# Decoder layer on eight cores: self-attention scores from 32-row float32 products in four row groups, residual and masks put into PSUM early

## The chip, the cores and the metric

One Trainium2 chip, all eight cores. Each core computes one batch element of the layer; the weights are the same on every core and there is no traffic between cores. The metric is the device time of one execution in microseconds, taken on the slowest core. Several executions of a kernel give a median.

## What is computed

A decoder layer of three sublayers, each followed by a layer norm without gain (post-norm). Per core x is 128 tokens by 512 features, and so is the context.

```python
x = _layernorm(x + self_attention(x))      # 32 heads of 16, 8 key/value heads, RoPE, causal mask
x = _layernorm(x + cross_attention(x, ctx))# 32 heads of 128, 4 key/value heads, keys = context and x (256)
x = _layernorm(x + ffn(x))                 # base 512x512 + bias, and 2 of 8 LoRA experts of rank 16

# self-attention
q = apply_rope(x @ Wq); k = apply_rope(x @ Wk); v = x @ Wv
scores = einsum('bhqd,bhkd->bhqk', q, k_h) / sqrt(16)      # k_h: each key head serves 4 query heads
scores = where(causal, finfo.min, scores)
ctx = einsum('bhqk,bhkd->bhqd', softmax(scores), v_h)
return ctx @ Wo
```

## The kernel before

All work of a core is one hand-ordered program per engine: TensorE, VectorE, ScalarE, GpSimd and the sync queue each run a list of instructions, and semaphores (`wait_ge`, `then_inc`) order them against each other. An engine takes its list in order, so a wait holds up all that stands behind it in the list.

**Self-attention** runs in eight waves, one for each key head with its four query heads. The sync queue brings x transposed (`xt`), wkv, the RoPE table, wq in four parts, the context, x (`xin`), and then the cross-attention weights as blocks n = 0, 1, 2, ... of 1 MB through four `raw` buffers. TensorE warms up with ten unread products (`WARM_START`), makes K and V (`project_kv`) and q in two halves (`project_q`) in plain float32. VectorE applies RoPE from PSUM and then splits q and k into a high float32r part and a low rest: `qpad` and `kpad` hold for each head 64 columns, of which are high, low, high and zero (`SLOT`). TensorE transposes these padded blocks, 16 for q and 8 for k (`transpose_q`, `transpose_k`), ScalarE copies them to `qt` and `kt` (`queries_scaled`, `keys_in_blocks`; VectorE has zeroed the other half of `kt`), and `scores(w)` adds for each wave a mask matmul (bf16 identity times mask) and two float32r matmuls of 128 rows, in one of three PSUM banks. VectorE takes the negated row maxima (`negated_maximum`), ScalarE the exponentials (`exponentials`), TensorE transposes the four probability blocks (`transpose_probs`), ScalarE copies them (`probs_copy`). For each pair of waves, chunk c, `weigh_values(c)` makes row sums and weighted values in column groups of 32 (`by_quadrant`), VectorE normalises (`attn_normalized`), `project_out(c)` multiplies by Wo into `WO_ACC`, to which `add_x` has added x by an identity matmul. Then VectorE runs layer norm (L989 on).

**Cross-attention** uses split products: each operand is a float32r high part and a low rest, three matmuls for each product (`passes`, all at line L373). A weight piece (128 x 512, a quarter of a block) needs its high part, `wh`, by ScalarE (`weights_high`, L710), by VectorE (`weight_high`, L970; six pieces, between the maxima) or by GpSimd (four pieces), and then its low part `wl` by GpSimd (L338, 72 in all). TensorE projects context keys and values (`project_keys(0)`, `project_values(0)`) while attention ends and layer norm runs; two key chunks stand between `project_out(1)` and `weigh_values(3)`. After layer norm it transposes x1 (`transpose_x1`), ScalarE and VectorE split it, and `project_keys(1)`, `project_queries(0)` and so on follow. Sixteen steps (two heads each) then make scores, softmax, values and output, with the projection of later query blocks between them. A DMA of block n waits until block n-4 is split.

The helper `copy` is L710 for every ScalarE copy, `low` is L922 for VectorE's subtractions, transposes are L364, q products L402, mask matmuls L443, score matmuls L446, weighing L468, output products L489.

Of the kernel before, what the change touches and what calls it, by code (L numbers as in the profile page):

```python
# [34 lines left out]
SLOT = 4 * HD  # L35
PAIRS = H // 2
# [43 lines left out]
def decoder(nc, x, xt_in, context, sa_wq, sa_wkv, sa_wo, stream, lora, base_b, table, out):  # L80
    with ExitStack() as ctx:
# [14 lines left out]
        xin = sbuf("xin", [P, D])  # L96
# [30 lines left out]
        qpad = sbuf("qpad", [P, H, SLOT], F32R, sa)  # L127
        kpad = sbuf("kpad", [P, KV, 2, SLOT], F32R, sa)
        qt = sbuf("qt", [P, PAIRS, T], F32R, sa)
        kt = sbuf("kt", [P, KV, 2, T], F32R, sa)  # L130
        vpad = sbuf("vpad", [P, KV, 3 * HD], F32, sa)
        onepad = sbuf("onepad", [P, 3 * HD], F32, sa)
        smax = sbuf("smax", [P, 3, GS], F32, sa)
# [42 lines left out]
        made, consts_in, x_in, wo_in, cx_in = (  # L176
            sem(n) for n in ("made", "consts_in", "x_in", "wo_in", "cx_in"))
# [5 lines left out]
        w_hi, w_hi_dve, w_hi_pool, w_split = sem("w_hi"), sem("w_hi_dve"), sem("w_hi_pool"), sem("w_split")  # L183
        xt_landed, kv_ready, q_ready = sem("xt_landed"), sem("kv_ready"), sem("q_ready")
        kt_zeroed = sem("kt_zeroed")
# [4 lines left out]
        pt_ready, pt_copied, sum_ready, at_ready = (sem(n) for n in ("pt_ready", "pt_copied", "sum_ready", "at_ready"))  # L190
# [25 lines left out]
        WARM_START, WARM_NORM = 10, 6  # L216
        X2B, FFB, AGB, LWB, IDLE = bank[0:2], bank[2:4], bank[4], bank[5], bank[6]

        def PT(w):

            return bank[3] if w == 0 or w % 2 else bank[4]
# [31 lines left out]
        POOL_PIECES = [(XK, j) for j in range(C)]  # L253
        DVE_PIECES = [(XV, j) for j in range(C)] + [(q_block(0), j) for j in range(2)]
        ACT_PIECES = [piece for piece in PIECES if piece not in POOL_PIECES + DVE_PIECES]

# [3 lines left out]
        def HIGH_SET(n, j):  # L260

            if (n, j) in POOL_PIECES:
                return w_hi_pool, POOL_PIECES.index((n, j)) + 1
            if (n, j) in DVE_PIECES:
                return w_hi_dve, DVE_PIECES.index((n, j)) + 1
            return w_hi, ACT_PIECES.index((n, j)) + 1

        @block.sync
        def _(sp):
# [10 lines left out]
            sp.dma_start(xin[:], x).then_inc(x_in, 16)  # L280
# [24 lines left out]
        def _(pool):  # L305
# [10 lines left out]
            pool.memset(kpad[:, :, :, 3 * HD:].bitcast(F32), 0.0).then_inc(made, 1)  # L316
# [595 lines left out]
        def _(dve):  # L912
# [45 lines left out]

            dve_pieces = iter(DVE_PIECES)

# [254 lines left out]
```

## Time and profile before

| | us |
|---|---|
| median of 3 runs | 151.63 |
| lowest, highest | 151.32, 164.12 |
| the profiled execution, its own time | 152.51 |
| its span, slowest core (core 1) | 150.6 |
| spans of the eight cores | 145.3 to 150.6 |

| engine, core 1 | busy us | share of the span | instructions |
|---|---|---|---|
| TensorE matmul (PE) | 133.8 | 89% | 836 |
| TensorE weight load (PEld) | 106.0 | 70% | 836 |
| VectorE (DVE) | 94.1 | 62% | 219 |
| ScalarE (ACT) | 97.5 | 65% | 235 |
| GpSimd (POOL) | 104.3 | 69% | 106 |

The span runs from a core's first to its last instruction; the time holds 1.9 us more around it. Ends of matmuls are modelled in the records, so the last of a group seems longer than its share. Busy shares are averages over stages with different limits; which wait ends last in a stage has to be read from that stage. A releaser behind "<-" is the instruction that ended an engine's idle time. Durations in the rows are of the profiled execution. A row with x8 stands for eight instructions in a row, with their joint busy time.

### The profile page before, as it was taken

How to read it: one execution, taken by the hardware profiler on the slowest of the kernel's cores; microseconds unless marked ns; L12 is line 12 of the kernel's file. 1: busy time of each engine (PE TensorE's matmuls, PEld its weight loads, DVE VectorE, ACT ScalarE, POOL GpSimd, SP SyncE). 2: the span in 40 equal slices, each digit the busy share in tenths (PEclk: the TensorE clock that was granted, in tenths of full speed). 3: DMA queues.
4: the chain of work that ended last, by engine and by line, in shares of the span. 5: the costliest groups of instructions: out<-in, count | busy, mean ns of one | idle time of the engine just before them, and what ended most of it. 6: DMA issues, size and time to landing. Idle time of an engine off the chain costs nothing.

```text
span 150.6 us, 2500 instructions; the slowest of 8 cores (145.3 to 150.6 us)
## 1 busy us (share of the span) xinstructions
PE 133.8 (89%) x836; PEld 106.0 (70%) x836; DVE 94.1 (62%) x219; ACT 97.5 (65%) x235; POOL 104.3 (69%) x106
## 2 busy tenths in 40 slices
PE   7539677898997999999999999999999999899960
PEld 2228445585665788889889988998889978664730
DVE  4041988496574315597776768667686698746843
ACT  3000459889935984999978798788887344543351
POOL 7003992337379999999999999999999999000000
PEclk9995999999999999999999999999999999999995
DMA  5899999800613576557645764576462000000001
GB/s 129 183 336 346 308 337 344 289 35 2 235 52 94 198 265 198 161 204 276 220 120 231 270 233 122 211 276 233 141 246 84 4 0 0 0 0 0 4 0 70
DMA packets 4914, 24.32 MB, mean 161 GB/s; under 512 B 675, under 2 KB 931, under 8 KB 2470
## 3 DMA queue, kind: packets, MB, share of 16 engines
q1 hardware_dynamic: 4758, 24.03, 47.3%
q8 instruction: 7, 0.11, 0.3%
q10 hardware_dynamic: 144, 0.13, 0.2%
q14 instruction: 5, 0.04, 0.1%
HBM read 23.90 MB, written 0.26 MB: 160 GB/s over the span
## 4 chain that ended last, share of the span: by engine, by line
PE 69%; DVE 12%; ACT 8%; DMA 6%; issue 2%; SPq 1%; ACTq 0%
PE bank L373 50%; PE bank L364 9%; DMA wq<-in_wq 6%; ACT probs L744 4%; PE bank L402 2%; PE bank L489 2%; PE bank L468 2%; DVE qpad L956 1%; DVE qpad L922 1%; ACT pt L710 1%; DVE stats L989 1%; ACT qt L710 1%; DVE xol L922 1%; PE bank L693 1%; PE bank L411 1%
## 5 line engine op out<-in xcount | busy, mean ns | idle before, releaser
L338 POOL TENSOR_TENSOR wl<-raw,wh 128x512 fp32r<-128x512 f32 x72 | 90.3, 1287 | 12.7 <-DVE wh L970 12.3
L710 ACT ACTIVATE wh<-raw 128x512 fp32r<-128x512 f32 x62 | 34.2, 631 | 0.0
L710 ACT ACTIVATE xpth<-bank 128x512 fp32r<-128x512 f32 x16 | 9.6, 600 | 14.1 <-PE bank L364 14.0
L373 PE MATMUL bank<-wh,xtl 128*128 128x512 f32 x40 | 17.1, 427 | 1.0 <-DVE xtl L922 1.0
L373 PE MATMUL bank<-wh,xth 128*128 128x512 f32 x40 | 15.7, 394 | 0.0
L373 PE MATMUL bank<-wl,xth 128*128 128x512 f32 x40 | 15.7, 393 | 0.0
L798 ACT ACTIVATE bank<-bank,xmax 128x256 f32<-128x256 f32 x32 | 14.3, 447 | 0.3 <-DVE xmax L1056 0.3
L1065 DVE TENSOR_SCALAR xp<-bank,xsum 128x256 f32<-128x256 f32 x32 | 14.0, 480 | 0.6
L1056 DVE TENSOR_REDUCE xmax<-bank 128x2 f32<-128x512 f32 x16 | 11.0, 686 | 3.8 <-PE bank L373 3.8
L373 PE MATMUL bank<-wh,xol 128*128 128x512 f32 x32 | 13.0, 407 | 0.2
L1077 DVE CAST xoh<-bank 128x256 fp32r<-128x256 f32 x16 | 6.8, 422 | 10.3 <-PE bank L373 10.3
L922 DVE TENSOR_TENSOR xptl<-bank,xpth 128x512 fp32r<-128x512 f32 x16 | 11.0, 688 | 3.1 <-ACT xpth L710 3.0
L373 PE MATMUL bank<-wl,xoh 128*128 128x512 f32 x32 | 12.5, 390 | 0.0
L373 PE MATMUL bank<-wh,xoh 128*128 128x512 f32 x32 | 12.5, 390 | 0.0
L364 PE MATMUL bank<-ident,xp 128*128 128x128 f32 x64 | 9.7, 274 | 0.3 <-DVE xp L1065 0.3
L710 ACT ACTIVATE kt<-bank 64x512 fp32r<-64x512 f32 x4 | 2.4, 590 | 11.5 <-PE bank L364 11.4
L373 PE MATMUL bank<-kh,xql 128*128 128x256 f32 x32 | 9.5, 297 | 0.0
L373 PE MATMUL bank<-xpth,vl 128*128 128x256 f32 x32 | 9.3, 289 | 0.1
L744 ACT ACTIVATE probs<-bank,smax 128x128 f32<-128x128 f32 x32 | 9.2, 400 | 0.0
L373 PEld LDWEIGHTS bank<-wh,xtl 128*128 128x128 f32 x40 | 7.5, 189 | 2.3 <-DVE xtl L922 1.3
L373 PE MATMUL bank<-kh,xqh 128*128 128x256 f32 x32 | 9.1, 284 | 0.0
L373 PE MATMUL bank<-xpth,vh 128*128 128x256 f32 x32 | 9.1, 283 | 0.0
(156 smaller groups left out, 309.2 us busy)
## 6 DMA issues: line engine op xcount, KB each, us to landing
raw<-in_stream SPq DMA_DIRECT2D x18, 1024.0 KB, 5.6
wq<-in_wq SPq DMA_DIRECT2D x4, 256.0 KB, 8.7
raw<-in_stream SPq DMA_DIRECT2D x2, 512.0 KB, 10.0
wo<-in_wo SPq DMA_DIRECT2D x1, 1024.0 KB, 16.2
raw<-in_lora SPq DMA_DIRECT2D x1, 528.0 KB, 3.4
wkv<-in_wkv SPq DMA_DIRECT2D x2, 256.0 KB, 4.8
xt<-in_xt SPq DMA_DIRECT2D x1, 256.0 KB, 3.3
cx_raw<-in_context SPq DMA_DIRECT2D x1, 256.0 KB, 8.5
```

The costliest lines, as they stand in the source:

```text
L338: pool.tensor_tensor(piece(wl, n, j), piece(raw, n, j), piece(wh, n, j).bitcast(F32), ALU.subtract).then_inc(w_split, 1)
L364: last = pe.transpose(dst[:, j * P:(j + 1) * P], s, ident[:])
L373: mm = pe.matmul(o, l, r, start=(first and i == 0), stop=(last and i == len(ops) - 1), skip_group_check=True)
L402: mm = pe.matmul(QB[a][:, 0:D // 2], xt[:, c, :], wq[:, a, c, :], start=(c == 0), stop=(c == C - 1), skip_group_check=True)
L468: mm = pe.matmul(o[quad * QUAD:(quad + 1) * QUAD, 0:T], stationary(w, (1 - e) * HD), pt[:, w % 4, i, :], start=(e == 0), stop=(e == 1), sk ...
L710: return act.activation(o, i, ACT.Copy, scale=scale)
L744: last = act.activation(probs[:, g % 2, i, :], SC[g % 3][:, i * T:(i + 1) * T], ACT.Exp, bias=smax[:, g % 3, i:i + 1])
L798: last = act.activation(s, s, ACT.Exp, bias=xmax[:, u % 2, j:j + 1], accum_out=xsum[:, u % 2, 0, j:j + 1])
L922: return dve.tensor_tensor(o, whole, high.bitcast(F32), ALU.subtract)
L1056: dve.tensor_reduce(xmax[:, u % 2, :], XS[u % 2][:, :].rearrange("p (j k) -> p j k", j=2), AX_X, ALU.max, negate=True).then_inc(xmax_set, 1)
L1065: last = dve.tensor_scalar(xp[:, u % 2, j, :], XS[u % 2][:, j * KEYS:(j + 1) * KEYS], xsum[:, u % 2, 1, j:j + 1], None, ALU.mult)
L1077: link(dve.tensor_copy(xoh[:, u % 2], XO[:, 0:2 * T]))
```

## The change

- **Scores.** The split into high and low parts is gone. q after RoPE goes unpadded in float32 to `qrot` (two halves of 256 columns), k to `kpad`, which now places each key head's 16 features once in the even and once in the odd half of 32 rows, zero elsewhere. There are four q transposes and four k transposes. `scores(half, slots)` multiplies 32-row slices of `qt` and `kt` in plain float32, four waves in four row groups and four PSUM banks (half 0), or two at a time (half 1).
- **Masks** go first: for waves 0 to 3 in place of four of ten warm-up products, for 4 to 7 when the exponentials have read the bank (`masked`).
- **x** is added from `xt` times identity, four chunks between the halves of `project_kv` and behind it; the DMA of `xin` goes.
- **VectorE** has no `weight_high` any more and no zeroing of `kt`; it copies the transposed probabilities of waves 1, 3 and 5 (`DVE_WAVES`). GpSimd makes the high part of block 1 (the context value weights) itself, ScalarE all of block 2.
- **Order.** `project_q(1)` comes after `scores(0)` and shares bank 0 with half 0. The context key chunks 0 and 1 move behind `project_out(3)`, `transpose_x1` between key chunks 2 and 3, `project_keys(1)` ahead of three of the context value chunks. ScalarE's `weights_high` calls are dealt anew: 3 and 1 before x1, then 4, 2 and 6 ahead of `queries_copy(0)`; before they were 6, 2, 2 and 4.
- **Banks** are assigned anew; a `weigh_values(c)` waits for each wave's copy on its own semaphore.

```diff
-        QB, KVB, QTB, KTB = (bank[0], bank[4]), bank[1], (bank[3], bank[7], bank[7], bank[5]), (bank[5], bank[6])
-        SC, SUM, AT, WO_ACC = (bank[2], bank[1], bank[0]), bank[5], bank[6], bank[7]
-        KB, VB, KXB, X1B = (bank[4], bank[0]), bank[1], bank[2], bank[3:5]
+        QB, KVB, QTB, KTB = bank[0], bank[1], (bank[1], bank[6]), bank[6]
+        SC, SUM, WO_ACC = bank[2:6], bank[6][:, 0:T], bank[7]
+        KB, VB, KXB, X1B = (bank[4], bank[0]), bank[1], bank[2], (bank[3], bank[5])
...
+        DVE_WAVES = (1, 3, 5)
...
+            def add_x(chunks):
+                for c in chunks:
+                    pe.matmul(WO_ACC[:, c * P:(c + 1) * P], xt[:, c, :], ident[:], start=(c == 0), stop=False,
+                              skip_group_check=True)
...
-            def scores(w):
-                if w % 2 == 0:
-                    pe.wait_ge(qt_copied, w // 2 + 1)
-                if w == 0:
-                    pe.wait_ge(kt_copied, 2)
-                if w == 4:
-                    pe.wait_ge(kt_copied, 4)
-                if w == 1:
                     pe.wait_ge(v_copied, 1)
-                if w >= 3:
-                    pe.wait_ge(exp_done, w - 2)
-                pe.matmul(SC[w % 3][:], identb[:], maskb[:].unsqueeze(1).to_broadcast([P, GS, T]),
-                          start=True, stop=False, skip_group_check=True)
+                else:
+                    pe.wait_ge(kt_copied, 1)
+                transpose_blocks(QTB[half], [qrot[:, half, j * P:(j + 1) * P] for j in range(2)]).then_inc(qt_ready, 1)
+            def masked(waves):
+                for w in waves:
+                    if w >= NS // 2:
+                        pe.wait_ge(exp_done, w - NS // 2 + 1)
+                    pe.matmul(SC[w % (NS // 2)][:], identb[:], maskb[:].unsqueeze(1).to_broadcast([P, GS, T]),
+                              start=True, stop=False, skip_group_check=True)
+            def scores(half, slots):
+                pe.wait_ge(kt_copied, 1)
+                pe.wait_ge(qt_copied, half + 1)
                 for j in range(2):
-                    mm = pe.matmul(SC[w % 3][:, 2 * j * T:2 * (j + 1) * T], qt[:, 2 * w + j, :], flat(kt[:, w]),
-                                   start=False, stop=(j == 1), skip_group_check=True)
-                mm.then_inc(s_ready, 1)
+                    for r in slots:
+                        rows = slice(r * QUAD, (r + 1) * QUAD)
+                        mm = pe.matmul(SC[r][:, 2 * j * T:2 * (j + 1) * T], qt[rows, 2 * half + j, :], kt[rows, half, :],
+                                       start=False, stop=(j == 1), skip_group_check=True)
+                        if j == 1:
+                            mm.then_inc(s_ready, 1)
...
             warm_up(WARM_START)
-            project_kv()
+            pe.wait_ge(made, 5)
+            masked(range(NS // 2))
+            project_kv(0)
+            add_x((0, 1))
+            project_kv(1)
+            add_x((2, 3))
             project_q(0, 0)
             project_q(0, 1)
-            pe.wait_ge(made, 7)
-            transpose_k(0)
-            transpose_k(1)
+            transpose_k()
+            transpose_q(0)
+            scores(0, range(NS // 2))
             project_q(1, 0)
-            transpose_q(0)
             project_q(1, 1)
-            scores(0)
+            transpose_probs(0)
+            transpose_probs(1)
+            masked((4, 5))
             transpose_q(1)
-            scores(1)
-            scores(2)
-            transpose_probs(0)
-            scores(3)
-            transpose_probs(1)
-            transpose_q(2)
-            transpose_q(3)
-            scores(4)
-            add_x()
+            scores(1, (0, 1))
             transpose_probs(2)
-            scores(5)
             weigh_values(0)
             transpose_probs(3)
-            scores(6)
+            masked((6, 7))
+            scores(1, (2, 3))
             transpose_probs(4)
-            scores(7)
             weigh_values(1)
             transpose_probs(5)
             project_out(0)
             transpose_probs(6)
-            transpose_probs(7)
             weigh_values(2)
             project_out(1)
-            project_keys(0, (0, 1))
+            transpose_probs(7)
             weigh_values(3)
             project_out(2)
             project_out(3)
-            project_keys(0, (2, 3))
-            project_values(0, range(C - 1))
+            project_keys(0, (0, 1, 2))
+            transpose_x1()
+            project_keys(0, (3,))
+            project_values(0, (0,))
+            project_keys(1)
             transpose_keys(0)
-            project_values(0, (C - 1,))
-            transpose_x1()
-            project_keys(1)
+            project_values(0, (1, 2, 3))
             project_queries(0)
...
-            act.wait_ge(made, 14)
+            act.wait_ge(made, 13)
             bring_table(ACT.Exp)
-            act.wait_ge(kt_zeroed, 2)
-            keys_in_blocks(0, 0)
-            keys_in_blocks(0, 1)
             act.wait_ge(roped_k, 1)
             copy(vpad[:, :, HD:2 * HD], KVB[:, KD:2 * KD].rearrange("p (g d) -> p g d", g=KV)).then_inc(v_copied, 1)
+            keys_in_blocks()
             queries_scaled(0)
-            keys_in_blocks(1, 0)
-            queries_scaled(1)
             exponentials(0)
             exponentials(1)
             probs_copy(0)
-            keys_in_blocks(1, 1)
+            queries_scaled(1)
             exponentials(2)
-            probs_copy(1)
-            queries_scaled(2)
             exponentials(3)
-            queries_scaled(3)
             probs_copy(2)
             exponentials(4)
-            probs_copy(3)
             exponentials(5)
             probs_copy(4)
             exponentials(6)
-            probs_copy(5)
             exponentials(7)
             probs_copy(6)
             probs_copy(7)
             bring_table(ACT.Sqrt)
-            weights_high(6)
+            weights_high(3)
             deviation(0)
+            weights_high(1)
+            rows_high(X1B, x1t_ready, x1_hi)
             keys_copy(0)
-            weights_high(2)
-            rows_high(X1B, x1t_ready, x1_hi)
             bring_table(ACT.Exp)
+            weights_high(4)
+            keys_high(0)
+            keys_copy(1)
             weights_high(2)
             values_high(0)
-            keys_high(0)
-            keys_copy(1)
-            weights_high(4)
+            weights_high(6)
             queries_copy(0)
...
-                link(dve.tensor_tensor(r1, r1, r2, ALU.add))
-                return r1
...
+                r1, r2 = (r.rearrange("p (h r) d -> p h r d", h=2) for r in rotate(KVB[:, 0:KD], KV, 2))
+                for e in range(2):
+                    last = dve.tensor_tensor(kpad[:, :, e, :, e, :], r1, r2, ALU.add)
+                last.then_inc(roped_k, 1)
...
+            def rope_q(half):
+                dve.wait_ge(q_ready, half + 1)
+                r1, r2 = (r.rearrange("p (r j e) d -> p r j (e d)", r=NS // 2, j=2)
+                          for r in rotate(QB[:, HALVES[half]], H // 2, half))
+                dve.tensor_tensor(qrot[:, half].rearrange("p (j r n) -> p r j n", j=2, r=NS // 2), r1, r2, ALU.add)\
+                    .then_inc(roped_q, 1)
+            def probs_copy(g):
+                dve.wait_ge(pt_ready, g + 1)
+                if g >= 4:
+                    dve.wait_ge(at_ready, g // 2 - 1)
+                dve.tensor_copy(pt[:, g % 4], chunked(PT(g))).then_inc(pt_copied_dve, 1)
...
-            for u in range(2):
-                dve.memset(kt[u * SLOT:(u + 1) * SLOT, :, 1 - u, :].bitcast(F32), 0.0).then_inc(kt_zeroed, 1)
+            dve.wait_ge(made, 6)
             dve.wait_ge(consts_in, 16)
             dve.wait_ge(kv_ready, 1)
             rope_k()
-            for part in range(2):
-                split_q(part, rotate_q(0, (part,)), 1)
+            rope_q(0)
             negated_maximum(0)
             negated_maximum(1)
-            second_half = rotate_q(1, (0, 1))
             negated_maximum(2)
-            split_q(2, second_half, 2)
+            rope_q(1)
             negated_maximum(3)
+            probs_copy(1)
             negated_maximum(4)
-            weight_high()
             negated_maximum(5)
             attn_normalized(0)
+            probs_copy(3)
             negated_maximum(6)
-            weight_high()
             negated_maximum(7)
-            weight_high()
             attn_normalized(1)
-            weight_high()
+            probs_copy(5)
             attn_normalized(2)
-            weight_high()
             attn_normalized(3)
-            weight_high()
             dve.wait_ge(proj_ready, 1)
             layer_norm(0, WO_ACC, x1_ready)
             rows_low(X1B, x1_hi, x1_split)
+            keys_low(0)
             values_low(0)
-            keys_low(0)
             keys_low(1)
             queries_low(0)
             cross_max(0)
```

## Rows read from the trace of the kernel before

**Rows 1.** The page's chain that ended last, shares of the span by engine.
```profile
PE 69%; DVE 12%; ACT 8%; DMA 6%; issue 2%; SPq 1%; ACTq 0%
```
**Rows 2.** Table by stage, core 1: stretch, length, busy of each engine, clock, DMA.
```profile
11.00:16.00 5.00, 4.99 (x19) 4.20 (x20) 1.25 (x5) 0.79 (x2) 2.20 (x3) 0.66 0.99 333
...
20.00:24.00 4.00, 2.82 (x17) 2.13 (x17) 3.33 (x8) 2.78 (x10) 3.44 (x4) 1.00 0.95 352
...
60.00:136.00 76.00, 75.28 (x458) 65.43 (x456) 54.94 (x120) 57.21 (x143) 68.04 (x59) 1.00 0.43 152
```
**Rows 3.** Chain in order of time, core 1, front: start us, us, what.
```profile
2.58 8.39 DMA wq<-in_wq
...
11.01 3.65 PE bank L402 x8
...
16.48 1.31 DVE qpad L922
```
**Rows 4.** Timeline, core 1, 18 to 24 us: start, us, engine, line, operation.
```profile
18.34 1.03 PE L402 MATMUL bank<-wq,xt 128*128 128x256 f32 x4
...
20.53 0.42 PEld L364 LDWEIGHTS bank<-ident,qpad 128*128 128x128 f32 x4 [0.92 <-DVE qpad L922]
20.53 0.66 PE L364 MATMUL bank<-ident,qpad 128*128 128x128 f32 x4 [0.71 <-DVE qpad L922]
...
21.72 2.17 ACT L744 ACTIVATE probs<-bank,smax 128x128 f32<-128x128 f32 x8
...
22.28 0.41 DVE L931 TENSOR_TENSOR rot<-bank,consts 128x256 f32<-128x256 f32 x1
22.32 1.28 POOL L338 TENSOR_TENSOR wl<-raw,wh 128x512 fp32r<-128x512 f32 x1
...
23.13 0.75 DVE L934 TENSOR_TENSOR rot<-rot 128x256 f32<-128x256 f32 x1
...
23.72 0.66 ACT L710 ACTIVATE pt<-bank 128x512 f32<-128x512 f32 x1
23.91 0.69 DVE L976 TENSOR_REDUCE smax<-bank 128x4 f32<-128x512 f32 x1
```
**Rows 5.** Timeline, core 1, 29 to 50 us: weighing, last wave, layer norm, x1 keys.
```profile
29.50 0.65 PE L468 MATMUL bank<-pt,onepad 128*32 128x128 f32 x16
...
34.25 0.94 DVE L980 RECIPROCAL share_of<-bank 128x128 f32<-128x128 f32 x1
...
34.65 1.22 ACT L744 ACTIVATE probs<-bank,smax 128x128 f32<-128x128 f32 x4
...
39.96 0.64 PE L468 MATMUL bank<-pt,onepad 128*32 128x128 f32 x16
...
43.17 0.70 DVE L989 BATCH_NORM_STATS2 stats<-bank 128x6 f32<-128x512 f32 x1 [0.89 <-PE bank L489]
...
45.21 1.00 DVE L1008 TENSOR_SCALAR x<-bank,meanvar,rms 128x256 f32<-128x256 f32 x2
...
49.18 0.50 PE L373 MATMUL bank<-wh,xtl 128*128 128x512 f32 x1 [1.05 <-DVE xtl L922]
```
**Rows 6.** Timeline, core 1, ScalarE's queue from 48 to 56 us.
```profile
48.63 1.28 ACT L813 ACT_TABLE_LOAD   x1
...
52.77 2.18 ACT L710 ACTIVATE wh<-raw 128x512 fp32r<-128x512 f32 x4
...
55.08 0.60 ACT L710 ACTIVATE qraw<-bank 128x512 f32<-128x512 f32 x1
```
**Rows 7.** Timeline, core 1: GpSimd's last nine splits, and TensorE near 111.7 us.
```profile
109.84 11.28 POOL L338 TENSOR_TENSOR wl<-raw,wh 128x512 fp32r<-128x512 f32 x9
...
111.73 0.39 PE L373 MATMUL bank<-wl,xth 128*128 128x512 f32 x1
```
**Rows 8.** Timeline of core 0: first q products and last wave's exponentials.
```profile
9.21 1.99 PE L402 MATMUL bank<-wq,xt 128*128 128x256 f32 x8 [1.59 <-DMA wq<-in_wq]
...
32.83 1.22 ACT L744 ACTIVATE probs<-bank,smax 128x128 f32<-128x128 f32 x4
```

More of the change, by code:

```diff
@@ L34 @@
 KD = KV * HD
-SLOT = 4 * HD
-PAIRS = H // 2
 NS = KV
@@ L173, in decoder @@
         xa.close()
[L176 to L177 removed]
+        made, consts_in, wo_in, cx_in = (
+            sem(n) for n in ("made", "consts_in", "wo_in", "cx_in"))
         wkv_in = [sem(f"wkv_in{half}") for half in range(2)]
@@ L252, in decoder @@
         PIECES = [(n, j) for n in range(BASE) for j in range(C)]
-        POOL_PIECES = [(XK, j) for j in range(C)]
-        DVE_PIECES = [(XV, j) for j in range(C)] + [(q_block(0), j) for j in range(2)]
-        ACT_PIECES = [piece for piece in PIECES if piece not in POOL_PIECES + DVE_PIECES]
+        POOL_PIECES = [(n, j) for n in (XK, XV) for j in range(C)]
+        ACT_PIECES = [piece for piece in PIECES if piece not in POOL_PIECES]
         def piece_no(n, j):
@@ L330, in _ @@
             for n, j in PIECES:
-                if n == XK:
-                    if j < C // 2:
+                if (n, j) in POOL_PIECES:
+                    if n == XK and j < C // 2:
                         pool.wait_ge(first_keys_in, 16)
@@ L388, in warm_up, with project_kv @@
                     pe.matmul(unread_bank[0:1, :], column, row, start=True, stop=True)
-            def project_kv():
-                pe.wait_ge(xt_landed, 16)
-                for c in range(C):
-                    if c % (C // 2) == 0:
-                        pe.wait_ge(wkv_in[c // (C // 2)], 16)
-                    mm = pe.matmul(KVB[:, 0:2 * KD], xt[:, c, :], wkv[:, c, :], start=(c == 0), stop=(c == C - 1))
-                mm.then_inc(kv_ready, 1)
+            def project_kv(half):
+                if half == 0:
+                    pe.wait_ge(xt_landed, 16)
+                pe.wait_ge(wkv_in[half], 16)
+                for c in range(half * C // 2, (half + 1) * C // 2):
+                    mm = pe.matmul(KVB[:, 0:2 * KD], xt[:, c, :], wkv[:, c, :], start=(c == 0), stop=(c == C - 1),
+                                   skip_group_check=True)
+                if half == 1:
+                    mm.then_inc(kv_ready, 1)
             def project_q(a, half):
+                if a == 1 and half == 0:
+                    pe.wait_ge(roped_q, 1)
                 pe.wait_ge(wq_in[2 * a + half], 16)
                 for c in range(half * C // 2, (half + 1) * C // 2):
-                    mm = pe.matmul(QB[a][:, 0:D // 2], xt[:, c, :], wq[:, a, c, :],
+                    mm = pe.matmul(QB[:, HALVES[a]], xt[:, c, :], wq[:, a, c, :],
                                    start=(c == 0), stop=(c == C - 1), skip_group_check=True)
@@ L405, in project_q @@
                     mm.then_inc(q_ready, 1)
-            def add_x():
-                pe.wait_ge(x_in, 16)
-                pe.wait_ge(qt_copied, 3)
-                pe.matmul(WO_ACC[:], ident[:], xin[:], start=True, stop=False, skip_group_check=True)
-            def transpose_k(half):
-                if half == 0:
-                    pe.wait_ge(roped_k, 1)
-                transpose_blocks(KTB[half], [flat(kpad[:, g]).bitcast(F32) for g in range(4 * half, 4 * half + 4)])\
-                    .then_inc(kt_ready, 1)
@@ L717, in weights_high @@
                         return
-                    if j == 0 or (n == q_block(0) and j == 2):
+                    if j == 0:
                         act.wait_ge(raw_in[n % RAWS], raw_count(n))
```

136 lines of the change are left out of this document (61 added, 75 removed).

## Prediction

> **What bounds the kernel now.** The share of the chain of waits comes first: TensorE holds 69% of it [rows 1]. The table by stage then splits the span. From 60 to 136 us TensorE is busy 75.28 of 76 us at full granted clock; the change touches nothing there, so it can only shift that block. Before it, from 20 to 24 us, TensorE is busy 2.82 of 4 us: a chain of latencies, where the expected time is won [rows 2]. The chain in order of time shows it: wq lands at 10.97, eight matmuls take 3.65 us, and VectorE splits the padded q, one piece of it in 1.31 us [rows 3].
>
> Three moments of core 1 carry the sum. The last wave's exponentials start at 34.65; layer norm starts at 43.17 (I call this moment B); the x1 key projection starts at 49.18 [rows 5]. What follows B is counted as B+t.
>
> **The front, wq to the last exponentials.** Kept: the cold 3.65 us; the stretch 11 to 16 us has a granted clock of 0.66, a mix of 1.2 and 2.4 GHz, after TensorE had waited for wq [rows 2, 3]. The new x products go into that wait and hide there. They are four chunks of two 128-column passes, about 0.1 us each by half of a 256-column pass in [rows 4]; without that cover they would cost 0.9 us. Four mask matmuls replace four warm-up matmuls of the same width, so cost nothing. Dropping the xin transfer frees the queue behind wq only.
>
> Step by step on core 1, q half 0 ready at 14.66:
> - rope: products 0.85 (22.28 to 23.13), then one sum instead of sum, copy and subtraction. The sum on row 23.13 took 0.75 and ended 0.28 after GpSimd's instruction [rows 4]: SBUF to SBUF, it waits for GpSimd. I take 0.45 here: 15.98.
> - two transposes and a half-bank copy: 0.45 + 0.45 (four take 0.66, a bank copy 0.66) [rows 4]: 16.9. The K transposes (four, not eight) and one K copy lie under the rope.
> - scores of four waves: 16 passes of 256 columns. Below bound: four pass in 1.03 us, so 16 serial need 3.6 with overlapping ends [rows 4]. Above bound: in column groups 16 passes of 128 columns took 0.65 us [rows 5] where serial ones by half of 1.03 need 2.06, ratio 3.2; so 16 of 256 columns take 1.15. Row groups write separate banks, like column groups separate partitions, so I take 1.1: 18.0.
> - first maximum 0.69 [rows 4]: first exponential at 18.7, against 21.72 [rows 4]. Gain 3.0.
>
> For ScalarE's 0.6 us bank copies and 1.1 us waves [rows 4] I then walk the queues. First two waves end 20.9, copy 0 21.5. Now ScalarE is held: q half 1 is ready at 19.7 (scores, then 8 passes), VectorE ends maximum 2 at 20.0, products at 20.9, and its sum meets GpSimd's splitting and ends at 21.95. Transposes of wave 1, two masks and q transposes follow (0.45, 0.43, 0.35): half 1 is copied at 23.6. A stall of 1.7 us, queued ahead of wave 2's exponentials. Waves 2 and 3, copy 2, 4 and 5, copy 4, 6: 23.6 + 5 x 1.13 + 2 x 0.6 + 0.05 = 30.5, the last wave's start. The scores of half 1 (two slots at once, 1.05 us) lie under exponentials; overlap gone, 0.85 more. Gain so far 34.65 - 30.5 = 4.15.
>
> **The tail to B.** Before: 43.17 - 34.65 = 8.5, with two key chunks in the middle. After: the last exponentials end 31.65, wave 5's copy on VectorE (behind a 0.94 reciprocal [rows 5] and a 0.3 product) about 31.75, weighing 1.0, projection 0.9, transposes and copy of wave 7 1.3: 35.0. From the last weighing to B before: 43.17 - 39.96 = 3.2 [rows 5]. B = 38.2, a gain of 5.0 in all.
>
> **What B hands back.** Two key chunks no longer fill the attention and now follow it. x1 is ready in halves at B+2.55 and B+3.05 (row 45.21: two halves in 1.00) [rows 5]. TensorE has nine matmuls of 0.23 till B+2.1, idles, transposes, does six more, and starts the x1 keys at B+4.8, not B+6.0; but then transposes of K and nine context value matmuls, 0.44 + 2.07, remain that before were done. Net +1.35.
>
> ScalarE's queue is next. From B+4.25: key copy 0.6, table 1.4, four weight pieces 2.18 [rows 6], two key copies 1.1 (the first free at B+8.2), two pieces 1.1, values 0.55, and now six pieces 3.25 ahead of the q copy, which was behind four. It ends about B+15.0. TensorE arrives at its transposes at B+10.1 + 2.78 + 0.44 + 0.69 = B+14.1. Stall 1.0 (0 to 2 by what ScalarE idles). Before, that copy began at 55.08 with the product just done [rows 6]. Total handed back: 2.35.
>
> **Sum.** Core 1: 5.0 - 2.35 = 2.65 us off a span of 150.6 (2.2 of contention and cold clock stay). Its own time is 152.51, 0.6% above the median 151.63, which is what I predict against. Other cores meet GpSimd at other places. On core 0 wq products start at 9.21 and the last wave at 32.83, 23.6 us apart [rows 8]; the new length is 30.5 - 11.01 - 1.65 of cold clock (3.65 against 1.99) = 17.85, a gain of 5.8, with the tail's 0.85 6.65, net 4.3. Which core is slowest changes; I take the middle of 2.65 and 4.3, 3.5: **151.63 - 3.5 = 148.1 us**.
>
> On the loads of the row groups: row 20.53 has four full loads in 0.42 us, 0.105 each, a 32-column load far less as 16 passes with their loads fit in 0.65 [rows 4, 5]. Cutting rows, not columns, keeps each at 128 columns. The Trainium skill (TensorE: Matmul & The Clock Gate, "LDWEIGHTS") says the same: load time goes by columns, and 32x128 costs what 128x128 costs. By that rule alone scores(0) is 16 x 0.105 = 1.7 us, not 1.1; by the same page's "Packing small matmuls" loads in other row groups overlap and four row tiles gave 3.07x, which by the row of four passes is 1.1 to 1.2.
>
> **Rivals.**
> - Loads bind: scores(0) costs 16 x 0.105 + 0.2 = 1.9, 0.8 more; the half-1 scores hide. 148.9 us. For: each load still has 128 columns. Against: loads run beside matmuls everywhere in the profile. The skill's LDWEIGHTS section is this rival's rule.
> - Row groups run one after another, so the change does not do what it says: 3.6 instead of 1.1, and 0.85 more before wave 4's transposes: +3.3, 151.4 us. Nothing in the trace has row groups; the column groups speak against.
> - GpSimd becomes the bound. It splits without a pause up to 121.12; the piece ten before its end is done at 121.12 - 10 x 1.25 = 108.6 and TensorE takes it at 111.73 [rows 7], slack 3.1. Before, the first piece of the second q block, 59 before the last, is done at 121.12 - 59 x 1.25 = 47.4 = B+4.2; now four pieces follow the table: B+6.35 + 0.55 + 1.25 = B+8.15, 3.95 later, while TensorE is 2.35 later. Slack 1.5. If ScalarE is 1.5 us later than I say it decides, and each further us costs one: about 149.5.
> - Slower: TensorE idles more from 15 us on and its clock falls to 1.2 GHz from there to B+5. Some 8.5 us of chain there is matmuls (2.1 to wave 1, 5.4 in the tail, 1 after B), each doubled: +8.5, 156.6 us. It is slower by over 2% from 6.5 us of doubled work on. Against: 20 to 24 us had clock 1.00 at 2.82 busy of 4 [rows 2], and I count about 3 of 4 after. For: that mix of 0.66 did occur once.
>
> **How the numbers follow.** Forecast 0.70, loads bind 0.08, serial row groups 0.10, GpSimd 0.07, clock 0.05. 148.1 is the likeliest. Low end: core 0's 4.3 with the ScalarE stall and a GpSimd contention of 0.5 away, 5.8: 145.8. High end: 2.65 less 2 of unseen stalls, or most of the serial case, 151.2. Beyond both I leave the clock case and half the serial one, with the forecast's own edges, 2 in 10. About 2% (148.6 and 154.7) is what a measurement tells from no change. Faster: 0.7 of the forecast's share, that is 0.49, and 0.03 of the loads' case: 0.52. Slower 0.05, the clock case. Within 2% the rest, 0.43.
>
> **What would show it.** Row groups: q-half-0 scores in about 1.1 us from first to last, against 1.9 or 3.6. Front: last wave's exponentials about 19.5 us after the first wq product on a cold core, 17.9 on a warm one. A hole of 1 to 2 us on ScalarE before wave 2, ended by TensorE's transposes. B 4.1 to 8 us earlier by core, and the x1 keys at B+4.8. A TensorE wait of about 1 us for the q copy near B+14. From the first q-block product to the end the length should be that of before plus that wait. Wrong if VectorE's sums wait for more than one GpSimd instruction, if ScalarE's hole moves behind wave 4, or if the q copy is late by more than 2 us.

## The result, and the profile after

The changed kernel takes 150.59 us (median of 20 runs, 148.21 to 163.87), the kernel before 152.32 us in the same comparison (20 runs). The ratio is **0.9864, 95% interval 0.982 to 0.9907**: faster by 1.4%, within the 2% that a measurement tells from no change. On the 151.63 us of the forecast that is 149.6 us, where 148.1 was predicted. The range (145.8 to 151.2) holds it, but 2.1 us were gained and not 3.5 (the two medians are 1.7 us apart). Ratios here take only executions within 1.5% of the fastest of their kernel, and executions above 160 us, in which a whole die shows a lower granted clock, are in no mean below.

The page of the changed kernel: the span, busy time by engine, the chain's shares, and GpSimd's costliest group.
```profile
span 147.6 us, 2480 instructions; the slowest of 8 cores (143.4 to 147.6 us)
...
PE 132.9 (90%) x838; PEld 104.6 (71%) x838; DVE 85.7 (58%) x202; ACT 94.4 (64%) x229; POOL 106.2 (72%) x109
...
PE 69%; DVE 11%; ACT 9%; DMA 5%; issue 2%; SPq 1%; ACTq 0%
...
L343 POOL TENSOR_TENSOR wl<-raw,wh 128x512 fp32r<-128x512 f32 x72 | 90.2, 1284 | 10.2 <-ACT wh L722 9.6
```
The chain has the shares of [rows 1] to within one point. VectorE lost 8.4 us of work (94.1 before). The two profiled spans are 3.0 us apart (147.6 against 150.6), more than the runs as a whole: this execution's own time is 149.43, 1.2 below its median.

The table by stage, core 5 (the slowest), columns as in [rows 2]:
```profile
11.00:16.00 5.00, 3.28 (x25) 2.63 (x27) 1.46 (x4) 0.98 (x2) 2.83 (x4) 0.90 1.05 313
...
14.00:20.00 6.00, 5.43 (x30) 3.98 (x30) 2.18 (x4) 2.57 (x9) 5.76 (x7) 0.72 0.99 284
...
60.00:136.00 76.00, 75.04 (x450) 63.56 (x449) 54.80 (x120) 55.06 (x139) 67.06 (x59) 1.00 0.43 146
```
From 60 to 136 us the block is what it was in [rows 2]: 75.04 busy of 76 us. New is the clock of 0.72 from 14 to 20 us: part of this stretch ran at 1.2 GHz. The other seven cores have no such stretch: their clock is 1.00 from 14 to 34 us. First core 3, then the means of both over the whole span:
```profile
14.00:20.00 6.00, 4.66 (x35) 3.40 (x36) 4.32 (x9) 2.74 (x10) 5.76 (x8) 1.00 0.97 298
```
```profile
core 3: 145.5 us, clock 0.989
...
core 5: 147.6 us, clock 0.979
```

The front has to be read where nothing disturbs it, so on core 3, timeline. Start, us, engine, line; behind "<-" what ended the engine's idle time. Its first half of the q products ended at 11.55.
```profile
12.27 0.61 POOL L332 CAST cxh<-cx_raw 128x512 fp32r<-128x512 f32 x1 [8.99 <-DMA cx_raw<-in_context]
12.44 0.71 DVE L950 TENSOR_TENSOR qrot<-rot 128x256 f32<-128x256 f32 x1
...
13.21 0.44 PE L369 MATMUL bank<-ident,qrot 128*128 128x128 f32 x2 [1.22 <-DVE qrot L950]
13.69 0.38 ACT L722 ACTIVATE qt<-bank 128x256 f32<-128x256 f32 x1 [1.06 <-PE bank L369]
...
14.21 1.15 PE L453 MATMUL bank<-kt,qt 32*128 32x256 f32 x16 [0.56 <-ACT qt L722]
15.35 1.89 DVE L964 TENSOR_REDUCE smax<-bank 128x4 f32<-128x512 f32 x3 [2.19 <-PE bank L453]
...
16.08 2.18 ACT L756 ACTIVATE probs<-bank,smax 128x128 f32<-128x128 f32 x8 [2.01 <-DVE smax L964]
...
19.05 0.63 PE L369 MATMUL bank<-ident,probs 128*128 128x128 f32 x4 [1.12 <-DVE qrot L950]
...
20.37 0.38 ACT L722 ACTIVATE qt<-bank 128x256 f32<-128x256 f32 x1 [1.63 <-PE bank L369]
20.65 2.17 ACT L756 ACTIVATE probs<-bank,smax 128x128 f32<-128x128 f32 x8
...
26.33 0.60 ACT L722 ACTIVATE pt<-bank 128x512 f32<-128x512 f32 x1 [0.88 <-PE bank L369]
26.82 2.31 ACT L756 ACTIVATE probs<-bank,smax 128x128 f32<-128x128 f32 x8
```
Sixteen score passes take 1.15 us. The first exponentials stand 4.53 us behind the q half. The hole ahead of wave 2 is the 1.63 us for which ScalarE waits at the second q copy (20.37). A second hole that the forecast didn't have, 0.88 us, stands ahead of wave 4's copy at 26.33. The sum qrot took 0.71: it began beside GpSimd's cast (12.27) and ended 0.27 after it. On cores 1, 2 and 7 no GpSimd instruction was running when it began, and it took 0.42; core 1:
```profile
10.79 0.42 DVE L950 TENSOR_TENSOR qrot<-rot 128x256 f32<-128x256 f32 x1
```

From layer norm on, core 5 (here B is 38.01):
```profile
38.01 0.70 DVE L981 BATCH_NORM_STATS2 stats<-bank 128x6 f32<-128x512 f32 x1 [1.22 <-PE bank L500]
...
42.76 0.40 PE L378 MATMUL bank<-wh,xtl 128*128 128x512 f32 x1
...
51.97 0.59 ACT L722 ACTIVATE qraw<-bank 128x512 f32<-128x512 f32 x1
52.62 0.66 PE L369 MATMUL bank<-ident,qraw 128*128 128x128 f32 x4 [0.46 <-ACT qraw L722]
...
105.08 15.01 POOL L343 TENSOR_TENSOR wl<-raw,wh 128x512 fp32r<-128x512 f32 x12
...
107.65 0.19 PEld L378 LDWEIGHTS bank<-wh,xtl 128*128 128x128 f32 x1 [0.24 <-POOL wl L343]
...
108.70 0.40 PE L378 MATMUL bank<-wl,xth 128*128 128x512 f32 x1
```
The x1 keys start at B+4.75, the q copy at B+13.96, and TensorE waits 0.46 us for it. GpSimd's last twelve pieces take 15.01 us, 1.25 each, so the one ten before the end is done at 120.09 - 12.5 = 107.6. TensorE reads it at 108.70, but `project_queries` waits once for both pieces of a half, ahead of the load at 107.65. Counted to that load no slack is left: it waited 0.24 us for GpSimd, and on the eight cores 0.21 to 0.27. The 3.1 us that the forecast reads from [rows 7] are counted to the later product too. In the kernel before, core 1, the load ahead of which that wait stands is
```profile
110.69 0.19 PEld L373 LDWEIGHTS bank<-wh,xtl 128*128 128x128 f32 x1
```
and the piece was done at 108.6: 2.1 us of slack.

### The profile page after: what moved, and what is told of

The parts are those of the page before. It is cut to its first block, busy times and chain, and to the rows that moved or that the text cites. A ratio compares the mean times of both kernels' runs of the same rounds, so it can differ in the third digit from the quotient of the medians.

```text
span 147.6 us, 2480 instructions; the slowest of 8 cores (143.4 to 147.6 us)
## 1 busy us (share of the span) xinstructions
PE 132.9 (90%) x838; PEld 104.6 (71%) x838; DVE 85.7 (58%) x202; ACT 94.4 (64%) x229; POOL 106.2 (72%) x109
## 4 chain that ended last, share of the span: by engine, by line
PE 69%; DVE 11%; ACT 9%; DMA 5%; issue 2%; SPq 1%; ACTq 0%
PE bank L378 44%; PE bank L369 11%; DMA wq<-in_wq 5%; ACT wh L722 4%; PE bank L412 3%; PE bank L453 3%; PE bank L476 3%; PE bank L500 3%; DVE stats L981 2%; ACT L824 1%; DVE qrot L950 1%; ACT kraw L722 1%; DVE xol L924 1%; PE bank L705 1%; PE bank L442 1%
## 5 line engine op out<-in xcount | busy, mean ns | idle before, releaser
L722 ACT ACTIVATE wh<-raw 128x512 fp32r<-128x512 f32 x64 | 35.4, 634 | 0.0
L378 PE MATMUL bank<-wl,xoh 128*128 128x512 f32 x32 | 12.5, 391 | 0.0
L378 PE MATMUL bank<-wh,xoh 128*128 128x512 f32 x32 | 12.5, 391 | 0.0
L378 PE MATMUL bank<-xptl,vh 128*128 128x256 f32 x32 | 9.0, 283 | 0.0
L378 PE MATMUL bank<-kl,xqh 128*128 128x256 f32 x32 | 9.0, 282 | 0.0
```

The lines of the kernel that those rows point to most:

```text
L378: mm = pe.matmul(o, l, r, start=(first and i == 0), stop=(last and i == len(ops) - 1), skip_group_check=True)
L722: return act.activation(o, i, ACT.Copy, scale=scale)
```

## The experiments

Lengths are from each profile, core by core: *front* is the end of the first half's q products to B, *rest* is B to the end. Means run over cores with no stretch at 1.2 GHz in the front, and none in the first q products ahead of it. Before: front 28.36 (six cores, 26.95 to 29.18), rest 107.49. After: front 24.42 (seven cores, 23.89 to 24.90), rest 109.57. "After" is the changed kernel, and each edit below is made to it unless another is named. Ratios stand against the kernel before. Populations of cores are over all runs of a kernel.

**The kernel again.** No edit.

> The changed kernel itself, beside the two others on one chip. Both theories: about 20% of cores under a clock of 0.975, slowest span 148.9, clean cores 145.0.

150.03 us, 0.9847 (0.9799 to 0.9895). The cores of its profile:
```profile
core 0: 148.2 us, clock 0.970
...
core 4: 142.9 us, clock 0.990
...
core 6: 148.4 us, clock 0.973
```
Table by stage, first of core 0, then of core 4:
```profile
14.00:20.00 6.00, 4.13 (x31) 2.84 (x24) 5.11 (x9) 2.66 (x9) 5.74 (x7) 0.99 1.05 406
...
20.00:28.00 8.00, 7.43 (x59) 5.00 (x59) 3.40 (x6) 4.98 (x18) 7.68 (x9) 0.58 1.01 304
```
```profile
14.00:20.00 6.00, 4.61 (x31) 3.05 (x29) 4.05 (x9) 4.67 (x18) 5.70 (x7) 1.00 0.99 325
...
20.00:28.00 8.00, 7.76 (x126) 5.45 (x126) 6.18 (x11) 6.26 (x21) 7.66 (x9) 1.00 1.00 347
```
TensorE was busy for 4.13 us of the first 6 on core 0 and for 4.61 on core 4. Then core 0 fell to 1.2 GHz for 6.8 us and did 59 matmuls in 8 us, where core 4 did 126. Its front took 27.7 us, against 23.8 to 24.25 on the undisturbed cores: some 3.5 us. A shorter stretch cost core 5 1.2 us in the profile of after. So the clock rival is real, but it falls on single cores, and the slowest core sets the time.

What came before the fall, core 0:
```profile
17.38 1.47 DVE L950 TENSOR_TENSOR qrot<-rot 128x256 f32<-128x256 f32 x1
...
19.00 0.63 PE L369 MATMUL bank<-ident,probs 128*128 128x128 f32 x4 [1.87 <-DVE qrot L950]
```
The second RoPE sum, which took 0.42 us on core 4, took 1.47 here beside GpSimd's splitting, and TensorE waited 1.87 us for it. The profiles of after, of this run and of four variants below with the same front or nearly so (key chunk back, pieces earlier, group by group, copies on ScalarE) hold 48 cores. On 23 of them that sum took 0.95 us or more, and eight of these show the longer stretch; of the other 25 one does. The stretch begins 0.3 to 2.2 us after TensorE's wait. That is a count made afterwards and no experiment, but it says which cores are at risk.

What spans go with what mean clock of a core, over all runs of a set. Rows of one set compare, since chips differ:

| set, kernel | cores | 0.985 or more: share, span | 0.975 to 0.985 | below 0.975 | slowest core, mean |
|---|---|---|---|---|---|
| A, before | 136 | 49%, 146.25 | 49%, 148.27 | 2%, 149.47 | 149.49 |
| A, after (this run) | 48 | 60%, 144.71 | 19%, 146.47 | 21%, 148.30 | 148.38 |
| B, before | 136 | 54%, 146.05 | 43%, 147.89 | 2%, 150.60 | 149.06 |
| B, after with ten products (below) | 48 | 100%, 144.80 | 0 | 0 | 145.87 |
| first set, after | 136 | 58%, 144.99 | 21%, 147.26 | 21%, 148.45 | 148.86 |

In set A an undisturbed core gains 1.5 us, the slowest of eight 1.1: one core in five is now below 0.975, against one in forty-five. The slowest core came out at 148.38 where 148.9 was expected.

**Ten products into waits.** They multiply constants, and nobody reads the result.
```diff
             transpose_k()
+            pe.wait_ge(v_copied, 1)
+            warm_up(4, bank[1])
             transpose_q(0)
+            pe.wait_ge(kt_copied, 1)
+            warm_up(2, bank[6])
             scores(0, range(NS // 2))
...
             transpose_probs(0)
+            warm_up(4, bank[6])
             transpose_probs(1)
```


> Ten unread bf16 products of 512 columns are put into three waits of TensorE in the front: four ahead of the first q transposes (it waited 1.2 us there), two ahead of the first scores (0.57), four ahead of the transposes of wave 1 (1.0). They lie inside the waits, so a core at full clock changes by under 0.1 us. Theory (the slowest core is one whose TensorE clock falls to 1.2 GHz in the stretch 14 to 28 us, for 3.4 or 6.8 us, which cost 1.3 and 3 us of the way to layer norm): far fewer cores show that, mean clock of the slowest core rises from 0.973 to 0.98 or more, slowest span from 148.9 to about 147. Rival (the spells have nothing to do with TensorE's idling, or they fall in the same number elsewhere): slowest span stays at 148.5 to 149.

147.62 us against 150.77: the medians are 2.1% apart, and the ratio by the rule above is 0.9855 (0.9801 to 0.9908). All 48 cores kept their clock, at 0.985 or more. The front is 24.28 us against 24.42, so the ten cost nothing there. Timeline of core 3:
```profile
12.58 1.03 PE L393 MATMUL bank<-const-bfloat16-1.0 128*1 128x512 bf16 x4
...
13.78 0.44 PE L369 MATMUL bank<-ident,qrot 128*128 128x128 f32 x2 [0.17 <-DVE qrot L955]
...
18.43 1.03 PE L393 MATMUL bank<-const-bfloat16-1.0 128*1 128x512 bf16 x4
...
19.64 0.63 PE L369 MATMUL bank<-ident,probs 128*128 128x128 f32 x4 [0.18 <-DVE qrot L955]
```
TensorE's waits of 1.22 and 1.12 us became 0.17 and 0.18. Against before of its own set an undisturbed core gains 1.25 us (1.5 without the products in set A), and the slowest 3.2, where the change alone gave 1.1. So filling is worth some 2 us on the slowest core, and nothing on an undisturbed one. The change as it stands was not run in set B; the variant below with all copies on ScalarE was, and there 18 of 80 cores are below 0.975 and the slowest averages 148.04. In set A 47 of 48 cores kept their clock with the products (last experiment) and 29 of 48 without. So the slow cores come from TensorE's idling in this front: with the waits filled they are gone.

**The same in the kernel before**, with nine products.
```diff
+            warm_up(4, bank[7])
             transpose_q(0)
...
+            warm_up(2, bank[7])
             transpose_q(1)
...
+            pe.wait_ge(kt_copied, 4)
+            warm_up(3, bank[6])
             scores(4)
```


> The kernel before, with nine unread products in its own front waits (four ahead of the first q transposes, two ahead of the second, three ahead of wave 4's scores); nothing of the change. Theory (its cores fall to 1.2 GHz in the front too, 87 of 192 against 61 of 152, but for 3.4 us at a time): nearly all cores clean at 146.1 us, slowest span from 149.2 to 147.3; set beside the changed kernel with the fill (144.8 and 145.9) the change itself is then worth 1.3 us on both. Rival (only the changed front has spells that cost): slowest span stays above 149.

151.7 us, 1.0002 (0.9963 to 1.0042). The share of undisturbed cores rose from 49% to 81% (set A), but their span rose too, 146.25 to 147.34, since here products stood on the path. Timeline of core 3 near wave 4's scores, in the kernel before and then in this run:
```profile
21.84 0.39 PE L443 MATMUL bank<-maskb,identb 128*128 128x512 bf16 x1 [0.25 <-ACT qt L710]
```
```profile
21.79 0.81 PE L388 MATMUL bank<-const-bfloat16-1.0 128*1 128x512 bf16 x3
...
22.54 0.39 PE L443 MATMUL bank<-maskb,identb 128*128 128x512 bf16 x1
```
Three products of 0.81 us took the place of a wait of 0.25. Ahead of the first q transposes core 3 had no wait at all, and the four put them 1.0 us later after the first q product (3.76 against 2.76). The slowest core averages 149.89 us, above 149 as the rival has it, but by the products' own cost it says nothing about the clock. Inconclusive: what the stretches cost the kernel before stays open, and so does why they were shorter there.

**Masks late**: is what is put into PSUM early worth anything?
```diff
-        WARM_START, WARM_NORM = 6, 6
+        WARM_START, WARM_NORM = 10, 6
...
-            masked(range(NS // 2))
             project_kv(0)
...
             transpose_q(0)
+            masked(range(NS // 2))
             scores(0, range(NS // 2))
```


> The four masks of waves 0 to 3 go back behind the q transposes, just ahead of the first scores; ten warm-up products again. Theory (they were hidden before the weights landed, and now stand on the path to the first scores, of which 0.4 us is a wait for ScalarE's q copy anyway): first score pass about 0.4 to 0.5 us later after q half 0, layer norm later by the same, per-core spans +0.4. Rival (they always fit under the q copy, so the early place buys nothing): layer norm within 0.1 us of the changed kernel's 24.4 us behind q half 0.

150.18 us, 0.9845 (0.9745 to 0.9945). Front 24.66 against 24.42. Where the first sum was not held up, the scores start 2.60 us after the q half, against 2.37 with the masks early: 0.23 later, where the theory said 0.4 to 0.5. Most of the four masks fits beside the q copy (TensorE's wait for it is 0.56 in the timeline above): putting them early buys 0.2 us. Of its 32 cores 28 kept their clock, so four masks in that wait may do part of what the ten products do; nothing here tests it alone.

**Score passes group by group.**
```diff
-                for j in range(2):
-                    for r in slots:
+                for r in slots:
+                    for j in range(2):
```


> The score products are issued row group by row group (both halves of one wave, then the next wave) instead of one of each group in turn. Theory (only neighbours in different row groups overlap): 16 passes spread over about 2.8 us instead of 0.94, q half 1 is 1.9 us later and with it wave 2; the first wave starts no later, as its own passes take the same 0.9 us; layer norm 1.5 to 2 us later behind q half 0 than 24.4. Rival (TensorE overlaps groups whatever the order): no change over 0.2 us.

150.57 us in the one run below 160 us, so there is no ratio; the lengths show no change: undisturbed fronts 23.83, 24.53 and 24.25 us. Timeline of core 2:
```profile
12.26 1.17 PE L453 MATMUL bank<-kt,qt 32*128 32x256 f32 x16 [0.56 <-ACT qt L722]
...
13.36 1.99 PE L412 MATMUL bank<-wq,xt 128*128 128x256 f32 x8
```
The 16 passes still start in fours, the first four at 12.257 to 12.301 us, though all of a group's passes now stand together in the program. Loads don't bind, and the order doesn't matter.

**All copies of probabilities on ScalarE.**
```diff
-        DVE_WAVES = (1, 3, 5)
+        DVE_WAVES = ()
...
             exponentials(2)
+            probs_copy(1)
```
(and likewise copy 3 behind exponentials 4, copy 5 behind exponentials 6; the three go from VectorE's queue)

> ScalarE again copies the transposed probabilities of waves 1, 3 and 5, and VectorE none. Theory (ScalarE's queue carries the waves once wave 2 has started): three copies of 0.6 us come in, one of them falls into the 0.87 us wait ahead of wave 4's copy; last wave 1.0 to 1.5 us later, layer norm the same. Rival (TensorE's order of transposes and weighing sets the pace): under 0.5 us.

149.7 us against 150.77, ratio 0.9996 (0.9936 to 1.0056). Front 24.11 us, not longer: the last wave starts 0.4 later, not 1.0 to 1.5, but from there to B it is 7.21 us, not 7.94. Moving three copies to VectorE bought nothing.

**One key chunk back into the attention.**
```diff
             transpose_probs(7)
+            project_keys(0, (0,))
             weigh_values(3)
...
-            project_keys(0, (0, 1, 2))
+            project_keys(0, (1, 2, 3))
```
(and the rest in the order that TensorE can have: values 0 and 1 ahead of the x1 keys, 2 and 3 behind the transposes)

> One of the key chunks that were moved behind attention goes back into it, between the transposes of wave 7 and the last weighing, where TensorE waits 0.73 us for ScalarE's copy; a value chunk takes its place after the x1 transposes. Theory (moved chunks are what the change hands back after layer norm starts): layer norm starts where it did (7.94 us after the last wave), and layer norm to end falls from 109.57 to 108.9 us, three matmuls of 0.23. Rival (the hand-back is ScalarE's queue, not the chunks): layer norm to end falls by under 0.2, as the q copy then ends the wait later in full: 0.69 more wait.

149.91 us, 0.9839 (0.974 to 0.9938). The last wave to B stays at 7.94, the rest is 109.13: 0.44 less, not 0.69. Timeline of core 1 (B is 34.90):
```profile
34.90 0.70 DVE L981 BATCH_NORM_STATS2 stats<-bank 128x6 f32<-128x512 f32 x1 [1.22 <-PE bank L500]
...
49.34 0.66 PE L369 MATMUL bank<-ident,qraw 128*128 128x128 f32 x4 [0.98 <-ACT qraw L722]
```
The wait for the q copy grew from 0.46 to 0.98 us and takes most of what the chunk gives: the q transposes start at B+14.44 instead of B+14.61, 0.17 earlier. This part is what the rival said (under 0.2). The other 0.27 is TensorE's wait for GpSimd near 107.65 us, which no core of this run has.

**ScalarE's pieces earlier.**
```diff
-            weights_high(1)
+            weights_high(3)
             rows_high(X1B, x1t_ready, x1_hi)
...
-            weights_high(4)
+            weights_high(2)
```


> ScalarE makes two more high parts between deviation and the x1 copies, where it idled 1.3 us, and two fewer behind the Exp table. Theory: the q copy comes 1.1 us earlier, TensorE's wait of 0.46 us there goes, layer norm to end falls by 0.4 to 0.5 us; GpSimd starts the second q block about 3 us earlier and its slack at the piece ten before its last grows from 1.1 to over 3 us. Rival (x1 copies are delayed by the two pieces): the x1 keys start later than 4.75 us after layer norm, gain 0 or a loss of 0.3.

150.13 us, 0.9894 (0.9812 to 0.9977). The rest is 109.15 to 109.34, 0.3 less, and the wait 0.36. The x1 keys stay at B+4.75. The q copy came at B+13.88, 0.08 earlier and not 1.1: the work ahead of it stands behind the copy of the transposed keys, which now waits for TensorE. Timeline of core 3:
```profile
43.43 0.60 ACT L722 ACTIVATE kh<-bank 128x512 fp32r<-128x512 f32 x1 [0.77 <-PE bank L369]
```
GpSimd's slack, counted to the load, rose from nothing to 1.8 us, so the 0.3 is mostly its wait, gone here too, and not the q copy.

**Wave 2's exponentials ahead of the second q copy.**
```diff
-            scores(1, (0, 1))
             transpose_probs(2)
+            scores(1, (0, 1))
...
-            queries_scaled(1)
             exponentials(2)
+            queries_scaled(1)
```


> ScalarE makes wave 2's exponentials ahead of the copy of q half 1, for which it idled 1.7 us, and TensorE transposes wave 2 ahead of the scores of waves 4 and 5. Theory (ScalarE's hole before wave 2 is on the path): last wave 0.6 us earlier, since the scores of waves 4 and 5 still wait for the q copy, spans -0.6. Rival (the path runs over TensorE and VectorE there, the scores and maxima of wave 4): last wave within 0.1 us, or later by the 0.4 us of transposes now ahead of the scores.

148.49 us, 0.9758 (0.9668 to 0.9847). The front is 23.65, 0.77 less (0.6 expected). Of this, 0.18 lies ahead of the first exponentials, where the swap cannot act; the swap itself gave some 0.6. Timeline of core 3:
```profile
16.91 1.21 ACT L756 ACTIVATE probs<-bank,smax 128x128 f32<-128x128 f32 x4
...
18.76 0.39 ACT L722 ACTIVATE qt<-bank 128x256 f32<-128x256 f32 x1 [0.64 <-PE bank L369]
...
21.15 2.18 ACT L756 ACTIVATE probs<-bank,smax 128x128 f32<-128x128 f32 x8 [0.48 <-DVE smax L964]
```
The hole ahead of wave 2 was an order of the queue: its scores had long been there.

**The three orders together**, and **the three with the ten products**:

> The key chunk put back, ScalarE's fill and wave 2 first, together. Theory: layer norm to end 109.57 less 0.43 less 0.30, and GpSimd's slack of 2.9 leaves both whole, so 108.8; with q half 0 to layer norm at 23.65 instead of 24.4 a clean core gains 1.5 us over the changed kernel. Rival (the wait for the q copy was shared, or the end is now GpSimd's): 109.1 or more.

> The three orders (key chunk put back, ScalarE's fill, wave 2 first) and the ten unread products together. Theory (orders and clock are separate gains): no core with a clock under 0.985, clean cores 143.9 us, slowest span 145.0 against 145.9 with the fill alone and 146.5 with the orders alone; ratio to before about 0.975. Rival (the products delay the transposes now that wave 2 is early): last wave 0.2 to 0.4 us later than with the orders alone.

The three: 147.98 us, ratio 0.9893 (0.9826 to 0.9959). Undisturbed spans 143.93, slowest 146.45 (set B). Against the 144.69 of the kernel with all copies on ScalarE in the same set that is some 0.8, where 1.5 was expected. The rest is 109.14, as the rival has it: the key chunk and the earlier pieces don't add up, since both end at the wait for the q copy, 0.98 again, and the wait for GpSimd can go only once. With the ten products: **147.01 us against 151.44, ratio 0.9692 (0.9656 to 0.9729)**. 47 of 48 cores kept their clock, at 143.89 as expected, and the slowest core averages 145.5 (145.0 expected; set A: 149.49 before). In its profile the slowest core is
```profile
core 5: 144.8 us, clock 0.998
```
About as much again as the change gained (0.9847 in the same set) comes on top of it, from orders and filled waits alone.

## Why the prediction came out too high a gain

**The step that failed** is the last of the sum: "Which core is slowest changes; I take the middle of 2.65 and 4.3, 3.5". Three things are wrong, in that step and in the terms under it.

*Both ends came from cores that before's trace shows disturbed.* Core 1 has the cold stretch of [rows 2], which the sum kept on both sides. Core 0 has one that the sum didn't see. Table by stage, kernel before, core 0:
```profile
15.00:23.00 8.00, 4.79 (x30) 3.40 (x29) 7.27 (x12) 6.28 (x18) 6.74 (x7) 1.00 0.97 313
...
23.00:27.00 4.00, 4.00 (x16) 2.58 (x15) 1.35 (x3) 2.12 (x6) 0.62 (x1) 0.57 0.99 342
```
and core 2 in the same stretch:
```profile
23.00:27.00 4.00, 3.75 (x48) 2.79 (x48) 1.82 (x5) 3.24 (x10) 1.28 (x1) 1.00 1.03 365
```
Core 0 did 16 matmuls where core 2 did 48. So the 23.6 us of [rows 8], from which the 4.3 was made, held a stretch at 1.2 GHz that was counted as removed work. It was worth 1.0 us: from the q half to the last wave core 0 took 21.6 us, cores 2 and 4 took 20.6. The six undisturbed cores had a front of 28.36 us before; 24.42 after is a gain of 3.9, and with 2.1 handed back 1.8 is left. The runs of set A give 1.5.

*The front's sum was too short.* This is the term under both ends. By its own steps, on core 3:

| from, to | predicted | measured | cause of the difference |
|---|---|---|---|
| q half 0 to scores | 2.24 | 2.66 | the sum waited for GpSimd, 0.71, taken as 0.45; where it did not (cores 1, 2, 7), 0.42 and 2.37 |
| scores to maximum | 1.1 | 1.14 | |
| q half 0 to first exponentials | 4.04 | 4.53 | the two above |
| to wave 2 | 4.9 | 4.57 | hole 1.63, predicted 1.7 |
| to wave 4 | 2.86 | 2.50 | |
| to wave 6 | 2.86 | 3.67 | a hole of 0.88 ahead of wave 4's copy: its transposes stand behind the scores of waves 6 and 7 |
| to last wave | 1.18 | 1.17 | |
| to B | 7.7 | 7.95 | |
| sum | 23.54 | 24.39 | 0.85 short |

*The clock is not a case of its own but one core's lot.* The rival was priced as one level for all cores, 8.5 us and 5 in 100. Measured it costs a single core 1.2 or 3.5 us, and some 20% of the cores now lie below a mean clock of 0.975. In the terms of the last step: an undisturbed core gained 1.5 us in set A, but the slowest of eight only 1.1. The rival's "Against" rested on one stretch of one core that kept its clock at 2.82 busy of 4 us; core 0 of the same trace, at 4.79 of 8, lost it.

What held:
- Row groups run side by side: 1.14 us against 1.1. Both rivals on them, loads that bind (1.9) and groups in series (3.6), fell. The Trainium skill (TensorE: Matmul & The Clock Gate, "Packing small matmuls") reports 3.07x for four row tiles. By that figure the 16 passes, put at 3.6 us in series, would take an estimated 1.2 us; the trace agrees with 1.15.
- x products and masks hidden: nothing of them shows on the path, and moving the masks changed 0.2 us.
- The hole ahead of wave 2: 1.63 against 1.7, and wave 2's exponentials first takes some 0.6 of it.
- What B hands back: 2.1 against 2.35, x1 keys at B+4.75 against B+4.8. Its first term came out at 1.3 against 1.35 (TensorE reaches the q transposes at B+14.15, before at B+12.83); the wait for the q copy at 0.46 against 1.0 (0.98 once a chunk had gone).

What missed besides: the GpSimd rival was set aside with 1.5 us of slack, and none was left. The slack of before was read one product too late, 3.1 for 2.1, and GpSimd now holds TensorE for 0.24 us on every core. That is the third part of the 2.1, and the only part of that rival that came.

What stays open: why the kernel before, with TensorE busy no more in its front, has more short stretches and far fewer long ones. Its own trial of filled waits did not settle it.

## What to carry to other kernels

Before two lengths of two traces are compared, each core's granted clock belongs beside them, in slices of the stretch compared and not only as its mean; work out the gain on cores that kept their clock, and the slowest core separately. In a chain of latencies on eight cores, products without a reader, put into waits that something else ends anyway, can be worth more than a shorter chain: here nothing on an undisturbed core and some 2 us on the slowest. Where a step moves work off a queue, look at what in that queue stands ahead of work that is ready: one swap in the order of two queues gave some 0.6 us. And a queue's slack is to be counted to the wait in the program, not to the product that reads the piece.

## What the runs showed of the hardware

- Single cores drop to 1.2 GHz in the middle of a front in which TensorE is busy 4.13 us of 6 and waits 1 to 2 us at a time between its products (core 0 of the kernel run again waited 1.87 for a sum of VectorE just before). Which cores it is changes from run to run; of the nine longer stretches in six profiles eight came after such a sum of 0.95 us or more. With these waits filled none of 48 cores has a mean clock below 0.985.
- Four row groups overlap over at least 16 float32 passes written group by group (1.17 us) as well as round by round (1.15).
- A sum of VectorE from SBUF to SBUF (128x256 float32) took 0.42 us with no GpSimd instruction running as it began, and 0.60 to 0.88 us where it began beside GpSimd's cast; the second such sum took up to 1.47 us beside the splitting.
